# Rotary attention: swapped halves of queries and keys copied across partitions by ScalarE, in place of products with swapped weights

### Which function is being tuned?

```python
def rotate_half(t):
    x1, x2 = jnp.split(t, 2, axis=-1)
    return jnp.concatenate((-x2, x1), axis=-1)
def apply_rope(pos, t):
    return t * jnp.cos(pos) + rotate_half(t) * jnp.sin(pos)
q = xn @ Wq
kv = xn @ Wkv
k, v = jnp.split(kv, 2, axis=-1)
q, k, v = map(to_heads, (q, k, v))
q = apply_rope(pos, q) * SCALE
k = apply_rope(pos, k)
sim = jnp.where(causal_mask, neg, jnp.einsum('bhid,bhjd->bhij', q, k))
out = jnp.einsum('bhij,bhjd->bhid', jax.nn.softmax(sim, axis=-1), v)
```

### Which lines change?

For the rotary block the products with swapped weights go: a unit is four products into one bank (four units in four banks). ScalarE copies each unit's bank into an SBUF tile `swapped` in four instructions of 32 partitions, each written 32 partitions higher or lower. VectorE waits for these copies, and multiplies the bank by the cosines and `swapped` by the sines. The waits follow: TensorE's projections wait by the values staged two tiles before, and the value products of the first half wait until the two query units have been read, those of the second half until all four have. Before, ScalarE had no work on the units of this block.

```diff
@@ TensorE
-                w = {k: W[name + "_" + k] for k in (("wq", "wqs", "wk", "wks") if rope else ("wq", "wk"))}
+                w = {k: W[name + "_" + k] for k in ("wq", "wk")}
 
                 def staged(t, r):
 
-                    pe.wait_ge(s["x3_staged"], 4 * t + (r + 1))
+                    pe.wait_ge(s["b_qk_read" if rope else "x3_staged"], 4 * t + (r + 1))
@@ queries_keys
                         if not start:
-                            if rope and r < 2:
-                                pe.wait_ge(s["b_v_staged"], 2 * n + (r - 3))
-                            elif not rope and r % 2 == 0:
+                            if r % 2 == 0:
                                 pe.wait_ge(s["b_v_staged"], 2 * n + (r // 2 - 3))
-                        elif t == 1 and not (rope and r >= 2):
-                            if rope:
-                                pe.wait_ge(s["b_qk_read"], r + 3)
-                            else:
-                                staged(0, r)
-                        if rope and r >= 2:
-                            pe.wait_ge(s["b_qk_read"], 4 * t + (r - 1))
+                        elif t == 1:
+                            staged(0, r)
                         src = HT3 if r < 2 else ksrc
-                        for i in range(2 if rope else 1):
-                            weight = w[("wq", "wk")[r // 2] + "s" * i]
-                            for c in range(4):
-                                f = 4 * (r % 2) + c
-                                mm = pe.matmul(PS[:, (2 * (r % 2) + i) if rope else r, c * P:(c + 1) * P],
-                                               weight[:, f * P:(f + 1) * P], src[:, t, :], start=True, stop=True)
+                        for c in range(4):
+                            f = 4 * (r % 2) + c
+                            mm = pe.matmul(PS[:, r, c * P:(c + 1) * P], w[("wq", "wk")[r // 2]][:, f * P:(f + 1) * P], src[:, t, :],
+                                           start=True, stop=True)
                         mm.then_inc(s["b_unit_ready"], 1)
@@ values
                         if not behind_keys:
                             pe.wait_ge(s["b_v_staged"], 2 * n + (a - 1))
-                        elif rope:
-                            pe.wait_ge(s["b_qk_read"], 4 * t + (7 + a))
                         else:
                             staged(t + 1, 2 * a + 1)
@@ ScalarE, units
-                    for r in which if name == "x3" else ():
+                    for r in which:
                         act.wait_ge(s["b_unit_ready"], 4 * (base + t) + (r + 1))
...
+                        else:
+                            if r >= 2 or not (isinstance(t, int) and t == 0):
+                                act.wait_ge(s["b_qk_read"], 4 * t + (r - 1))
+                            for j in range(4):
+                                last = act.activation(swapped[32 * (j ^ 1):32 * (j ^ 1) + 32, r % 2], PS[32 * j:32 * j + 32, r], ACT.Copy)
+                            last.then_inc(s["b_swapped"], 1)
@@ VectorE, units
-                        dve.wait_ge(s["b_unit_ready"], 4 * n + (r + 1))
+                        dve.wait_ge(s["b_swapped"], 4 * n + (r + 1))
...
-                        for k in range(2):
-                            last = tt(r64[:, r % 2, k], PS[:, 2 * (r % 2) + k].rearrange("p (c n) -> p c n", c=4),
+                        for k, x in enumerate((PS[:, r], swapped[:, r % 2])):
+                            last = tt(r64[:, r % 2, k], x.rearrange("p (c n) -> p c n", c=4),
                                       W[("ropeq", "ropek")[r // 2]][:, k * P:(k + 1) * P].unsqueeze(1).broadcast_to([P, 4, P]), ALU.mult)
```

More of the change, by code:

```diff
@@ L195, in decoder_program @@
         r64 = hatm[:].rearrange("p a b c -> p (a b c)")[:, 0:2048].rearrange("p (r i c t) -> p r i c t", r=2, i=2, c=4)
+        swapped = hatm[:].rearrange("p a b c -> p (a b c)")[:, 2048:3072].rearrange("p (r n) -> p r n", r=2)
         v64 = place["v64"].rearrange("p (a c n) -> p a c n", a=2, c=8)
@@ L257, in decoder_program @@
             x0_residual x0_lines x0_split lines_ready d_source d_kv d_kv_staged d_distance d_abs d_hat d_keys d_values d_values_copied d_products d_scores
-            d_shifted d_exps d_weights d_spread d_weighed d_summed b_unit_ready b_qk_read b_staged b_vsrc b_v_ready b_v_staged b_wvo b_wvo_staged b_scores
+            d_shifted d_exps d_weights d_spread d_weighed d_summed b_unit_ready b_swapped b_qk_read b_staged b_vsrc b_v_ready b_v_staged b_wvo b_wvo_staged b_scores
             b_masked b_shift b_exp b_sum x3_staged b_probs b_turned b_copied b_y b_yadd lam_in lam_exp diff_var diff_rstd m_gate_up m_silu m_hidden m_down
@@ L1256, in units @@
                 def units(t, which):
-                    for r in which if name == "x3" else ():
+                    for r in which:
                         act.wait_ge(s["b_unit_ready"], 4 * (base + t) + (r + 1))
-                        act.activation((q64, k64)[r // 2][:, 4 * (r % 2):4 * (r % 2) + 4].rearrange("p c n -> p (c n)"), PS[:, r], ACT.Copy,
-                                       scale=0.125 if r < 2 else 1.0).then_inc(s["x3_staged"], 1)
+                        if name == "x3":
+                            act.activation((q64, k64)[r // 2][:, 4 * (r % 2):4 * (r % 2) + 4].rearrange("p c n -> p (c n)"), PS[:, r], ACT.Copy,
+                                           scale=0.125 if r < 2 else 1.0).then_inc(s["x3_staged"], 1)
+                        else:
[4 more added lines that the diff above has]
+                            last.then_inc(s["b_swapped"], 1)
                 def exps(t):
```

### Where does the old version spend its time?

One profiled execution on the slowest core, in us unless ns is written; L12 is line 12 of the kernel. 1 busy time (PEld: TensorE's weight loads), 2 busy tenths in 40 slices (PEclk: granted clock), 3 DMA queues, 4 the chain that ended last, 5 costly groups with the idle time before them and its releaser, 6 DMA issues.

```text
span 1044.3 us, 20111 instructions
## 1 busy us (share of the span) xinstructions
PE 728.5 (70%) x7763; PEld 509.1 (49%) x7763; DVE 576.2 (55%) x1250; ACT 329.0 (32%) x602; POOL 290.4 (28%) x372
## 2 busy tenths in 40 slices
PE   2775588879958999867797665556293589984050
PEld 2553143346647777545465454445292376653040
DVE  6775766654446766668445555586211546555421
ACT  1111455523211222345332543453030145541010
POOL 3131011112444535401245344011303102220605
PEclk9887699988989999978998665688587689996585
DMA  9100000000100000000040000000151400005152
GB/s 367 61 1 1 7 7 6 2 2 23 38 16 1 2 2 0 1 1 1 8 164 28 1 1 1 1 2 1 46 173 42 192 2 2 1 1 201 50 153 58
DMA packets 28662, 43.53 MB, mean 42 GB/s; under 512 B 6720, under 2 KB 20288, under 8 KB 28080
## 3 DMA queue, kind: packets, MB, share of 16 engines
q1 hardware_dynamic: 21904, 36.06, 10.0%
q0 software_dynamic: 1808, 4.07, 1.3%
q10 hardware_dynamic: 4880, 2.43, 0.8%
HBM read 34.52 MB, written 7.60 MB: 40 GB/s over the span
## 4 chain that ended last, share of the span: by engine, by line
issue 55%; POOL 14%; PE 10%; POOLq 8%; DVE 7%; DMA 3%; ACT 1%; DVEq 1%; ACTq 0%; SPq 0%
POOLq L1403 4%; POOL ln_rstd L1404 3%; PE PS L784 3%; POOLq L1538 2%; POOL X L1537 2%; PE PS L935 2%; POOL hatm L1547 2%; PE PS L943 1%; POOL probs L1509 1%; POOL arena L1504 1%; DMA outs<-hatm 1%; DMA hatm<-slots 1%; POOL slots L1542 1%; POOL mx L1445 1%; DVE probs L1609 1%
## 5 line engine op out<-in xcount | busy, mean ns | idle before, releaser
L784 PE MATMUL PS<-HT,arena 128*128 128x128 f32 (+1 forms) x640 | 81.1, 287 | 6.4 <-DVE hatm L1609 4.7
L1402 POOL TENSOR_TENSOR ln_var<-ln_mv,eps_col 128x1 f32<-128x1 f32 (+1 forms) x66 | 16.6, 251 | 239.8 <-DVE ln_mv L1616 215.7
L784 PEld LDWEIGHTS PS<-HT,arena 128*128 128x128 f32 x640 | 76.7, 199 | 10.7 <-DVE hatm L1609 6.0
L884 PE MATMUL PS<-HT,wx 128*128 128x512 f32 x160 | 80.5, 630 | 1.5 <-ACT HT L1073 1.5
L1537 POOL TENSOR_TENSOR X<-X,arena 128x512 f32<-128x512 f32 x40 | 50.6, 1267 | 80.2 <-DVE arena L1609 80.1
L372 PE MATMUL PS<-pack_const,H 128*128 128x128 f32 x96 | 21.4, 379 | 63.5 <-DVE H L1621 50.4
L1609 DVE TENSOR_TENSOR arena<-arena,PS 128x512 f32<-128x512 f32 x40 | 27.5, 687 | 60.7 <-ACT arena L1295 60.7
L801 PE MATMUL PS<-hat,vsrc 128*64 128x512 f32 x256 | 59.4, 600 | 1.9 <-ACT arena L1260 1.7
L1504 POOL TENSOR_TENSOR arena<-hatm 128x512 f32<-128x512 f32 x32 | 40.1, 1276 | 65.2 <-DVE hatm L1609 65.2
L1509 POOL TENSOR_TENSOR probs<-probs,rden 128x512 f32<-128x512 f32 x32 | 32.7, 1045 | 90.5 <-DVE rden L2031 90.3
L892 PEld LDWEIGHTS PS<-wx,arena 128*128 128x128 f32 x320 | 42.3, 195 | 24.9 <-issue 15.8
(11 more groups left out here) (390 smaller groups left out, 1703.0 us busy)
## 6 DMA issues: line engine op xcount, KB each, us to landing
arena<-in_w SPq DMA_DIRECT2D x16, 512.0 KB, 5.0
arena<-in_w SPq DMA_DIRECT2D x8, 1024.0 KB, 11.2
wx<-in_moe SPq DMA_DIRECT2D x20, 192.0 KB, 2.3
arena<-in_attn SPq DMA_DIRECT2D x1, 3072.0 KB, 21.1
slots<-hat SPq DMA_DIRECT2D x1, 2048.0 KB, 14.3
arena<-in_attn SPq DMA_DIRECT2D x1, 2048.0 KB, 7.8
hatm<-slots SPq DMA_DIRECT2D x8, 256.0 KB, 3.1
outs<-hatm ACTq DMA_DIRECT2D x8, 256.0 KB, 2.9
```

Of the source, the lines that this page charges most:

```text
L784: mm = pe.matmul(PS[:, (2 * (r % 2) + i) if rope else r, c * P:(c + 1) * P], weight[:, f * P:(f + 1) * P], src[:, t, :], start=True, stop= ...
L884: mm = pe.matmul(bank(2 * h + i), wx[:, p, i], HT[:, 512 * h:512 * h + 512], start=True, stop=True)
```

### How fast was the old version?

| what | before |
|---|---|
| median of three runs | 1046.79 us |
| profiled execution: its own time / its span | 1046.14 us / 1044.3 us |
| TensorE (PE) busy over the span | 728.5 us (70%) |
| VectorE (DVE) busy | 576.2 us (55%) |
| ScalarE (ACT) busy | 329.0 us (32%) |
| GpSimd (POOL) busy | 290.4 us (28%) |
| granted TensorE clock, mean | 0.831 |
| stretch of 376 to 396 us, in the rotary block: PE / DVE / ACT / POOL busy | 19.34 / 14.57 / 4.08 / 11.90 of 20.00 us |
| same stretch: granted TensorE clock | 1.00 |

### Did it help?

The kernel now needs 3.6% more time.

The change makes the kernel slower: 1085.62 us median (1084.08 to 1087.29, four runs) against 1047.17 us in the same runs, a ratio of 1.036 with a 95% interval of 1.0328 to 1.0393. That is 38.4 us more, where 16 were forecast.

A forecast was written before the change was run, and what follows sets the result against it. A ring of waits through ScalarE was taken to bound the tile in TensorE's place: 1046.8 + 13 (six tiles) + 2 (first two tiles) + 3 (clock), about 1064 us. Likeliest 1063 us, between 1055 and 1073 eight times in ten.

The forecast's parts named there:

- the copies on the ring: ScalarE's sixteen copies a tile, about 8.6 us, priced from two copies of 512 columns in 1.08 us.
- the ring: Waits from one turn of the probabilities to the next, through ScalarE: about 18.1 us a tile, 2.1 more than before.
- the start: First two tiles of the rotary block: about 2 us added in the same way as in the later tiles.
- the clock: TensorE's lower granted clock over 6.9 us of its work in each tile: 0.5 us a tile, 3 us together.
- The gain that didn't come: Six steady tiles at 11.6 us each, were TensorE still the limit: about 26 us given back.
- VectorE's last unit and its handover: VectorE's multiplying of a tile's last unit, half of 2.48 us: 1.3 us with the handover.
- the value products and the handover to ScalarE: Second half of the value products before the next turn, 1.8 us; handovers take the sum from 17.9 to about 18.1.
- the other side: Copies of 32 partitions overlap or cost about half: tile about 14 us, kernel 1036 us; faster by over 0.2%: 0.08.

### Why was the prediction right in its mechanism and too small in its size?

The kernel was forecast at 1063 us, between 1055 and 1073, and took 1085.6. The direction and the cause hold; the size of three terms does not. These are the copies on the ring, the start and the clock, and together they are about 18 of the 22.6 us missed. (The terms of the forecast add up to 1064.8 us, so 1.8 more were lost in rounding down to 1063.)

**The cause.** The forecast was that removing half of the projections would free TensorE but that sixteen copies a tile on ScalarE, four for each of four units (a unit is one bank of queries or keys), would close a ring of waits from one turn of the probabilities to the next: turn, scores, output, first unit, all copies with the exponential among them, VectorE's last unit, half of the value products, next turn. That is what the trace shows, and the copies are the main cause of the outcome: with them alone left out (VectorE reads the bank itself, all other new waits are kept) the kernel took 1047.98 us, 37.6 us less than with them and no more than before (ratio 1.0011, 0.9995 to 1.0027). With three copies a unit in place of four, over the same partitions and columns, it took 1062.35 us. And with the copies in place the sixteen of a tile stand on the ring for 9.6 us, with the exponential 10.7 of its 19.4 at full clock.

**The gain that didn't come.** The forecast named 26 us as what TensorE's shorter work would give if TensorE stayed the limit, and put no part of it into the sum. That was right: without copies a tile took 16.4 us, not 11.6, and 15.3 where the clock stayed full, against 15.9 before. VectorE and GpSimd, each behind the other, don't release the value products until 11.4 us after the turn, and these take 5.1 us, partly at half clock. (The change removes 16 products a tile, and not 32 as the forecast said: one product stands as two records in the profile. The 3.84 us were read for the whole and hold.) TensorE's 97% busy share in the stretch before did not mean that it alone was the limit; another chain stood 0.6 us behind it.

**The ring, forecast 18.1 us, measured 19.4 at full clock.** The step that failed is "two copies of 512 columns took 1.08 us, so sixteen take about 8.6 us". They took 9.6: the copies of 32 partitions start 0.60 us apart, each behind the end of the one before, while the two copies that I had taken the price from cover 128 partitions and overlap by 0.1 us. That is 1.0 of the 1.3 us. Three copies of 128 partitions a unit came 0.49 us apart, those of 64 and 32 partitions 0.60; whether the count of partitions or the change from one range to another does it, no run separates. The Trainium skill, "ScalarE: Activation LUTs", section "What ACT_TABLE_LOAD costs", says that activations behind each other overlap by about 93 ns; the runs agree for 128 partitions, 0.596 us long and 0.49 apart, and not for fewer. VectorE's last unit and its handover took 1.5 us instead of 1.3, and the value products and the handover to ScalarE the rest. Six tiles make 8 us of the miss.

**The clock in the tiles, forecast 0.5 us, measured 0.9.** I took a mean clock of 0.80 from a stretch with a similar busy share, from 436 to 470 us. Two things were wrong with it. Only its first 10 us belong to the rotary block, which ends at about 446 us in the kernel before and not at 470, the rest to the block behind; and 0.80 over 6.9 us of work on the ring would be 1.7 us, so the 0.5 doesn't follow from it. The fall isn't spread either: TensorE waits 5.1 us until the first two units have passed ScalarE, VectorE and GpSimd, and the first half of the value products then runs wholly at half clock, 3.68 us, off the ring. The second half, on the ring, does so in every second tile, and takes 1.94 us in the others. With products that nobody reads put into its gaps, the granted clock stayed at 1.00, each tile took 19.4 us, and the kernel 1076.9 us in place of 1085.6. Six tiles make 2.6 us of the miss. The Trainium skill, "TensorE: Matmul & The Clock Gate", section "HAM oscillation — how this bites in real kernels", describes a clock that falls in the wait for a transfer in every iteration of a loop; the trace agrees, though the wait is for other engines here: the first half of the value products ran at a granted clock of 0.50 in each of two tiles.

**The start, forecast 2 us, measured 9.5.** "The first two tiles add about 2 us in the same way" was never summed. These rows of the kernel before are the load of the exponential's table, the first projections, the first scores and the first turn:

```profile
308.54 1.28 ACT L1265 ACT_TABLE_LOAD   x1
...
308.67 9.22 PE L784 MATMUL PS<-HT,arena 128*128 128x128 f32 x64 [0.96 <-ACT HT L1075]
...
320.70 1.16 PE L819 MATMUL PS<-arena 64*64 64x64 f32 x64 [2.81 <-POOL arena L1504]
...
334.47 1.09 PE L835 MATMUL PS<-pack_const,probs 128*128 128x128 f32 x8
```

The first scores came 2.7 us later (323.36 against 320.70 us), and from there to the first turn it took 7.0 us more (20.8 against 13.8): the second tile's sixteen copies stand there one behind the other, where ScalarE had idled before, and between them the load of the exponential's table (1.28 us), which before was done ahead of the first scores. With the products that nobody reads the start was 3.4 us shorter, so that much of it is TensorE at half clock. This makes 7.5 us of the miss, nearly as much as the ring.

**Unaccounted.** The start and the six tiles explain 36.0 of the 38.4 us. Some 2.4 us lie outside them, in unchanged instructions; no run settles them. They are within what varies there: in the kernel without the copies this part of the block is 0.2 us longer than before, and its profiled execution 5.3 us (1051.47 against 1046.14).

**The way to the other side.** It was said that copies of 32 partitions might cost half, and the time then fall to 1036 us. They cost the same as copies of 128 (0.588 and 0.596 us), and crossing partitions adds nothing: with the copies left on their own partitions the kernel took 1085.66 us.

### What carries over to other kernels?

A pass that must be cut by partitions pays for every piece in full: before trading matrix products for copies on another engine, multiply the number of instructions by the spacing of that very shape, and lay the result along the ring, not beside the engine's idle share (ScalarE was busy 4 of 20 us here, and still had no room). When work leaves a saturated engine, look for the second chain before counting the gain, and price the products that follow its new waits at half clock. Sum the fill of a pipeline like its steady state: here it was a quarter of the loss.

### What did the runs show of the hardware that was not expected?

- Copies of 512 columns on ScalarE start 0.49 us apart on all 128 partitions and 0.60 on 64 or 32, though one alone takes 0.59 to 0.60 us either way. The smaller ones also took another range of partitions each time, and no run tells the two apart.
- Idle products can make a kernel faster: 8.7 us less (1076.92 for 1085.62) with 24 products a tile that nobody reads, because the granted clock stays at 1.00 instead of 0.80.
- A product of VectorE that reads `swapped` takes longer beside GpSimd. The timeline of the change has one over GpSimd's normalisation (376.47 to 378.51 us):

```profile
377.74 1.31 DVE L1606 TENSOR_TENSOR hatm<-hatm,pack_const 128x512 f32<-128x512 f32 x1
```

  Alone it takes 0.68 us, and without the copies, where VectorE reads only PSUM and one SBUF operand, four products beside the same GpSimd work took 2.48 us. Here that stood off the ring, but for 0.12 us of the last product. The Trainium skill, "SBUF — State Buffer", section "Who interferes with whom", says that a product with both inputs in SBUF contends with GpSimd's reads; by that rule the trace agrees, 1.31 against 0.68 us.
